# Two batches of expert 0's rows selected on the chip, one batch's gate scores moved behind the last values, scatters regrouped, and wide idle products

**Profile.** One profiled execution on the slowest core, in us unless ns is written; L12 is line 12 of the kernel. 1 busy time (PEld: TensorE's weight loads), 2 busy tenths in 40 slices (PEclk: granted clock), 3 DMA queues, 4 the chain that ended last, 5 costly groups with the idle time before them and its releaser, 6 DMA issues. The chain is left out here.

```text
span 1004.5 us, 16986 instructions
## 1 busy us (share of the span) xinstructions
PE 917.0 (91%) x5640; PEld 723.9 (72%) x5640; DVE 602.7 (60%) x1950; ACT 488.5 (49%) x879; POOL 439.0 (44%) x416
## 2 busy tenths in 40 slices
PE   7899999998679999999992888899999879999997
PEld 5566767765579999999991555566666468888886
DVE  6677798977544444434443778587787336363535
ACT  7266666664114443433445155566667444333332
POOL 5453444427543323323334446346353554534333
PEclk9899999999779999999996999899999799999999
DMA  5443222201224333333104573453421010202211
GB/s 196 145 174 131 75 77 93 74 28 53 89 83 129 106 136 115 115 136 132 45 37 136 194 230 100 133 165 102 161 88 32 2 53 1 95 28 90 75 42 43
DMA packets 51965, 98.90 MB, mean 98 GB/s; under 512 B 7579, under 2 KB 23835, under 8 KB 51766
## 3 DMA queue, kind: packets, MB, share of 16 engines
q1 hardware_dynamic: 48822, 89.62, 26.5%
q0 software_dynamic: 3072, 8.39, 2.6%
HBM read 61.63 MB, written 36.36 MB: 98 GB/s over the span
## 5 line engine op out<-in xcount | busy, mean ns | idle before, releaser
L885 ACT ACTIVATE a_probs<-a_ps_b 128x512 f32<-128x512 f32 x240 | 142.1, 602 | 73.5 <-PE a_ps_b L961 68.7
L528 POOL TENSOR_SCALAR_AFFINE_SELECT a_probs<-a_probs 128x512 f32<-128x512 f32 x128 | 80.9, 649 | 142.9 <-ACT a_probs L885 142.7
L2025 PE MATMUL exp_ps_o<-w_both,exp_h_hi 128*128 128x512 f32 x320 | 115.8, 402 | 0.0
L961 PE MATMUL a_ps_b<-a_q_st,a_k_st 104*128 104x256 f32 (+3 forms) x384 | 107.7, 344 | 5.6 <-ACT a_probs L885 3.3
L1247 DVE CUSTOM_DVE_ANT_0 a_masked_s<-a_ps_a,a_mask_f 128x512 f32<-128x512 f32 (+1 forms) x128 | 76.6, 621 | 34.8 <-PE a_ps_a L942 27.0
L1938 ACT ACTIVATE exp_h_hi<-shared 128x320 fp32r<-128x320 f32 x128 | 54.3, 440 | 86.9 <-PE shared L2008 86.4
L942 PE MATMUL a_ps_a<-a_k_st,a_q_st 96*128 96x512 f32 (+1 forms) x192 | 90.5, 487 | 6.3 <-DVE a_nmax L1247 5.3
L1247 DVE CUSTOM_DVE_ANT_0 a_masked_s<-shared,a_mask_f 128x512 f32<-128x512 f32 (+1 forms) x128 | 76.6, 620 | 31.7 <-PE shared L942 29.4
L2171 POOL TENSOR_TENSOR dense_h_lo<-dense_mixed,dense_h_hi 128x512 fp32r<-128x512 f32 x40 | 53.2, 1330 | 97.0 <-ACT dense_h_hi L2236 97.0
L961 PEld LDWEIGHTS a_ps_b<-a_q_st,a_k_st 104*128 104x128 f32 x384 | 73.6, 199 | 29.4 <-ACT a_probs L885 16.3
L1982 DVE SCALAR_TENSOR_TENSOR exp_h_lo<-shared,exp_h_hi 128x320 fp32r<-128x320 f32 x128 | 61.4, 490 | 55.5 <-ACT exp_h_hi L1938 54.1
(11 more groups left out here) (311 smaller groups left out, 2236.4 us busy)
## 6 DMA issues: line engine op xcount, KB each, us to landing
w_raw<-in_m_w SPq DMA_DIRECT2D x16, 1024.0 KB, 5.3
scratch<-a_hi SPq DMA_DIRECT2D x24, 512.0 KB, 2.9
dense_mix_rows<-mix_rows SPq DMA_DIRECT2D x9, 768.0 KB, 6.2
scratch<-a_lo SPq DMA_DIRECT2D x24, 256.0 KB, 3.0
a_q_st<-scratch SPq DMA_DIRECT2D x64, 96.0 KB, 2.2
a_k_st<-scratch SPq DMA_DIRECT2D x64, 96.0 KB, 2.3
exp_rows<-dispatched SPq DMA_DIRECT2D x9, 640.0 KB, 3.9
dispatched<-kept_sub SPq DMA_DIRECT2D x9, 512.0 KB, 2.8
```

What stands on the lines that cost most here:

```text
L528: nc.gpsimd.affine_select(out=blocks, in_=blocks, compare_op=ALU.is_ge, fill=0.0, base=0, pattern=[[0, HPG], [1, P]], channel_multiplier=- ...
L885: nc.scalar.activation(probs[:, k, :], ps_b[k % B_BANKS][:, :], ACT.Exp, scale=scale).then_inc(exps, 1)
L961: last = nc.tensor.matmul(ps[:, at:at + wd], k_st[t % STACKS][0:TAIL, h, j * P:(j + 1) * P], q_st[t % STACKS][0:TAIL, h // PER_TILE, j * P ...
L2025: nc.tensor.matmul(bank[:, :], h[0][:, f, rows_at], w2["both"][:, f, :, :].rearrange("p k d -> p (k d)"), start=(f == 0), stop=False, skip ...
```

**Timings so far.**

| | before |
|---|---|
| time, median of 3 | 995.89 us |
| time of the profiled execution | 1006.31 us |
| its span | 1004.5 us |
| busy: PE, DVE, ACT, POOL | 917.0, 602.7, 488.5, 439.0 us |
| PE busy, tenths, slices 9 to 13 (about 226 to 352 us) | 9 8 6 7 9 |
| granted PE clock, tenths, the same slices | 9 7 7 9 9 |
| last rank product (rk) of batch 2; of batch 3 | 257.15; 278.94 us |
| end of PE's work in the seam; of POOL's last scatter in it | 290.82; 291.15 us |
| first work of the expert phase, on ACT; its first real product, on PE | 294.96; 297.73 us |
| POOL's four scatters there, from and to (1.28 us apart) | 295.76 to 300.58 us |
| POOL's subtraction for the lower part of the second weights | 306.23 to 310.86 us |

**Computes.**

```python
# x: 4 batches x 512 tokens x 256
x = x + layernorm(attention_rope(layernorm(x), ...))     # 16 heads of 16
x = x + layernorm(moe(layernorm(x), Wg, w1, w2))
...
def moe(x, Wg, w1, w2):                                  # 2048 tokens, 8 experts, 640 places in each
    probs = softmax(xr @ Wg)
    gate_vals, expert_idx = top_k(probs, 2)
    pos = (running count of earlier choices of the same expert)
    kept = pos < 640
    dispatched[e, pos] = xr[token]                       # for every kept choice
    h = relu(einsum('ecd,edf->ecf', dispatched, w1))
    expert_out = einsum('ecf,efd->ecd', h, w2)
    out = (sum of the two experts' rows of each token, weighed by gate_vals)
```

**Modification.** It selects batch 2 as well as batch 3 for expert 0 on the chip, so that only batches 0 and 1 must be scattered before expert 0's rows are loaded. Batch 2's gate scores move from behind the last step into it, and its choice and counts with them. The load's products (`first_of_memory`) and those of batch 2's first tile now stand between the gate scores and the ranks of batch 3. DVE takes the lower parts of batch 3 from POOL, and ACT takes its normed rows from DVE. Tile 13's scatters move into the expert phase, where they now wait for the first two hidden products. The runs of 36 and 6 small identity products become 1 to 3 products of 512 columns.

```diff
@@ -43,6 +43,12 @@
+def keep_busy(nc, ps, ident, cols, count):
...
+    for _ in range(count):
+        nc.tensor.matmul(ps[:, 0:SEQ], ident[:, :], cols, start=True, stop=True)
...
@@ -165,6 +171,7 @@
+LATE = 13
...
@@ -275,8 +282,8 @@
-        final = [("lg", 2, 0)] + final[0:2] + [("rk", 2, 0)] + final[2:]
-        final = final + [("rt", last, 0), ("rt", last, 1), ("lg", last, 0), ("rk", last, 0)]
+        put(("lg", 2, 0), 17, 5, 17, 8)
+        final = final[0:2] + [("rk", 2, 0)] + final[2:] + [("rt", last, 0), ("rt", last, 1), ("lg", last, 0), ("rk", last, 0)]
...
@@ -377,10 +384,15 @@
-            one_hot = [spare[i // 3][:, i % 3 * CAP:(i % 3 + 1) * CAP] for i in range(TPB)]
-            last_rows = [[spare[1 + k][:, CAP + i * D:CAP + (i + 1) * D] for i in range(TPB)] for k in range(2)]
+            chip_rows = [[[spare[b][:, (k * TPB + i) * D:(k * TPB + i + 1) * D] for i in range(TPB)] for k in range(2)]
+                         for b in range(2)]
+            HALF = CAP // 2
+            halves = [spare[2][:, m * HALF:(m + 1) * HALF] for m in range(6)]
+            halves += [a[:, 0:HALF] for a in hi + lo] + [a[:, 0, 0:HALF] for a in q_st[0:2]]
+            row_bias = sb("row_bias", [P, TPB])
...
+            bias_ready, tile_added = sem("bias_ready"), sem("tile_added")
...
@@ -502,7 +514,7 @@
             if rope:
...
-                sp.wait_ge(scattered, 16 * 2 * (TILES - TPB))
+                sp.wait_ge(scattered, 16 * 2 * 2 * TPB)
...
@@ -585,12 +597,12 @@
-            def scatter(n):
+            def scatter(n, choices=(0, 1)):
...
-                for k in range(2):
+                for k in choices:
...
@@ -601,10 +613,11 @@
-            def rows_lower(i):
...
-                pool.wait_ge(rows_hi, i + 1)
-                nc.gpsimd.tensor_tensor(last_rows[1][i], tile(sub, TILES - TPB + i), last_rows[0][i].bitcast(F32),
+            def rows_lower(b, i):
...
+                pool.wait_ge(rows_hi, (b - 2) * TPB + i + 1)
+                pool.wait_ge(ry_ready, b * TPB + i + 1)
+                nc.gpsimd.tensor_tensor(chip_rows[b - 2][1][i], tile(sub, b * TPB + i), chip_rows[b - 2][0][i].bitcast(F32),
...
@@ -694,18 +707,18 @@
             if rope:
+                slot_columns()
...
-                slot_columns()
-                for n in range(8, 11):
-                    scatter(n)
+                for i in range(TPB):
+                    rows_lower(2, i)
...
-                scatter(11)
+                pool.wait_ge(keep["first_rows"], 16)
+                scatter(8)
+                scatter(9, (0,))
...
-                for i in range(TPB):
-                    rows_lower(i)
-                pool.wait_ge(keep["first_rows"], 16)
-                for n in range(TILES - TPB, TILES - 2):
+                scatter(9, (1,))
+                for n in range(10, LATE):
...
@@ -792,9 +805,17 @@
             def rows_upper(i):
...
-                act.wait_ge(ry_ready, TILES - TPB + i + 1)
-                act.wait_ge(pv_done, 3 * STEPS)
-                nc.scalar.copy(last_rows[0][i], tile(sub, TILES - TPB + i)).then_inc(rows_hi, 1)
+                act.wait_ge(ry_ready, 2 * TPB + i + 1)
+                nc.scalar.copy(chip_rows[0][0][i], tile(sub, 2 * TPB + i)).then_inc(rows_hi, 1)
...
+            def rows_of_last(i):
...
+                n = (BATCH - 1) * TPB + i
+                act.wait_ge(bias_ready, 1)
+                nc.scalar.activation(chip_rows[1][0][i], tile(x, n), ACT.Identity, bias=row_bias[:, i:i + 1],
+                                     scale=rstd[:, n:n + 1]).then_inc(rows_hi, 1)
+                nc.scalar.activation(tile(sub, n), tile(x, n), ACT.Identity, bias=row_bias[:, i:i + 1],
+                                     scale=rstd[:, n:n + 1]).then_inc(ry_ready, 1)
...
             def combine_scale(n):
...
@@ -912,15 +933,18 @@
+            if rope:
+                route_exp(2)
+                for i in range(TPB):
+                    rows_upper(i)
...
             if rope:
-                route_exp(2)
...
+                for i in range(TPB):
+                    rows_of_last(i)
...
-                for i in range(TPB):
-                    rows_upper(i)
...
@@ -1076,11 +1100,9 @@
-            HALF = CAP // 2
...
             def first_of_memory():
...
-                turn_identity(nc, ps_b[1], ident, 6)
...
@@ -1091,19 +1113,19 @@
-            def first_of_chip():
...
-                turn_identity(nc, ps_b[1], ident, 6)
-                for i in range(TPB):
-                    for half in range(2):
-                        pe.wait_ge(hot_e0, 2 * i + half + 1)
-                        for c in range(KC):
-                            for k, ready in ((0, rows_hi), (1, rows_lo)):
-                                pe.wait_ge(ready, i + 1)
-                                nc.tensor.matmul(first["banks"][2 * c + half][:, 0:HALF],
-                                                 last_rows[k][i][:, c * P:(c + 1) * P],
-                                                 one_hot[i][:, half * HALF:(half + 1) * HALF], start=False,
-                                                 stop=(i == TPB - 1 and k == 1), skip_group_check=True)
+            def first_of_chip(b, i):
...
+                for half in range(2):
+                    n = (b - 2) * TPB + i
+                    pe.wait_ge(hot_e0, 2 * n + half + 1)
+                    for c in range(KC):
+                        for k, ready in ((0, rows_hi), (1, rows_lo)):
+                            pe.wait_ge(ready, n + 1)
+                            last = nc.tensor.matmul(first["banks"][2 * c + half][:, 0:HALF],
+                                                    chip_rows[b - 2][k][i][:, c * P:(c + 1) * P],
+                                                    halves[(2 * n + half) % len(halves)], start=False,
+                                                    stop=(n == 2 * TPB - 1 and k == 1), skip_group_check=True)
+                last.then_inc(tile_added, 1)
...
@@ -1141,6 +1163,7 @@
+            FINAL_TURNS = {("ot", BATCH - 1, 0): 1, ("rk", 2, 0): 1, ("rt", BATCH - 1, 0): 3, ("lg", BATCH - 1, 0): 1}
...
             for T in range(STEPS + 2):
...
@@ -1175,15 +1198,19 @@
             for name in FINAL:
-                if name == ("rt", BATCH - 1, 0):
-                    turn_identity(nc, ps_b[1], ident, 36)
-                elif rope and name == ("out", BATCH - 1, 0):
-                    pe.wait_ge(exps, STEPS * PROBS)
-                    turn_identity(nc, ps_b[1], ident, 6)
+                if rope and name in FINAL_TURNS:
+                    if name == ("ot", BATCH - 1, 0):
+                        pe.wait_ge(exps, STEPS * PROBS)
+                    keep_busy(nc, ps_b[1], ident, mask_f[:, :], FINAL_TURNS[name])
+                if rope and name == ("rk", BATCH - 1, 0):
+                    first_of_memory()
+                    first_of_chip(2, 0)
...
             if rope:
-                first_of_memory()
-                first_of_chip()
+                for i in range(1, TPB):
+                    first_of_chip(2, i)
+                for i in range(TPB):
+                    first_of_chip(3, i)
...
@@ -1387,22 +1414,40 @@
-                if b == BATCH - 1:
-                    first_slots()
...
-            def first_slots():
...
-                at = slice(TILES - TPB, TILES)
+            def first_slots(b):
...
+                at = slice(b * TPB, (b + 1) * TPB)
...
-                for i in range(TPB):
+                dve.wait_ge(exps, STEPS * PROBS)
...
+            def rows_lower(b, i):
...
+                dve.wait_ge(rows_hi, (b - 2) * TPB + i + 1)
+                dve.wait_ge(ry_ready, b * TPB + i + 1)
+                nc.vector.tensor_tensor(chip_rows[b - 2][1][i], tile(sub, b * TPB + i), chip_rows[b - 2][0][i].bitcast(F32),
+                                        ALU.subtract).then_inc(rows_lo, 1)
...
+            def select(b, first_tile, end):
...
+                for i in range(first_tile, end):
...
-                        cols = slice(half * (CAP // 2), (half + 1) * (CAP // 2))
-                        nc.vector.tensor_scalar(one_hot[i][:, cols], columns[:, cols], slot_e0[:, i:i + 1], None,
-                                                ALU.is_equal).then_inc(hot_e0, 1)
+                        n = (b - 2) * 2 * TPB + 2 * i + half
+                        if n >= len(halves):
+                            dve.wait_ge(tile_added, (n - len(halves)) // 2 + 1)
+                        nc.vector.tensor_scalar(halves[n % len(halves)], columns[:, half * HALF:(half + 1) * HALF],
+                                                slot_e0[:, i:i + 1], None, ALU.is_equal).then_inc(hot_e0, 1)
...
+            def last_bias():
...
+                at = slice((BATCH - 1) * TPB, TILES)
+                dve.wait_ge(x_root, BATCH)
+                nc.vector.scalar_tensor_tensor(row_bias[:, :], mean[:, at], -1.0, rstd[:, at], ALU.mult,
+                                               ALU.mult).then_inc(bias_ready, 1)
...
```

(26 more changed lines are left out.)

**Outcome.** Change in run time: -0.65%.

The changed kernel takes 991.75 us (median of 7 runs, 986.95 to 992.42) against 995.92 us of the kernel before (7 runs, 994.90 to 997.67). The ratio is 0.9935, with a 95% interval from 0.9918 to 0.9953: faster by 4.7 to 8.2 parts in a thousand. In a later set of runs the same kernel took 986.74 us (4 runs) against 995.85 us (17 runs), ratio 0.9914, from 0.9891 to 0.9938. The two medians differ because the runs of the changed kernel fall into two groups, five at 991.23 to 992.42 us with a mean granted clock of 0.963 and six at 986.18 to 989.50 us with 0.967 to 0.973. The profiled execution took 992.42 us, its span is 990.7 us.

What follows compares the result with a forecast made beforehand. The prediction took the seam, a serial chain at a low granted clock, as the bound; 0.5 + 0.9 + 1.7 + 2.2 - 0.5 = 4.8 us gained gave 991.1 us, range 987.0 to 996.3.

Steps and rivals of the forecast that it cites:

- the serial chain: The seam was taken as a serial chain at a low granted clock that nothing overlaps.
- POOL's root: Variance ready at 265.65, root taken at 266.69 behind a scatter; POOL free then in the new order: 0.9 us gained.
- The projection: Ahead of the output projection PE no longer waits for batch 2's ranks, ACT already being late: 0.5 us gained.
- The scores: Gate scores took 3.55 us; if the wide products raise the clock before them, 1.7 us gained.
- Behind the scores: PE's stretch from the gate scores to its end: 15.15 us becomes about 12.9 at the high clock, 2.2 us gained.
- The second weights: Expert phase: two more scatters and the later start push POOL's subtraction from 306.2 to about 308: 0.5 us lost.
- The other side, a low clock: Clock stays low through scores and load's products, transposes and projection delayed, second weights stalled: about 998 us; slower 0.10.
- the forecast's 0.6 us lost there: Behind the gate scores, 0.6 us lost instead of 2.2 us gained if the clock stays low.
- the forecast's premise: Nothing overlaps the seam, so what leaves it leaves the whole time.

**Why the prediction was right, and where its parts were not.**

The forecast was 991.1 us, 4.8 us faster; measured were 991.75 us, and 986.74 us in a second set. The direction and the serial chain held; that the size came so close in the first set was partly luck, as the parts show. They are set against a second profile of the kernel before (994.35 us, near its median of 996.37, where the first profile had taken 1006.31); each line of the table is the time from the last step's value products to the mark, in that profile and in the first one of the changed kernel.

| mark | before, us | after, us | gained up to it |
|---|---|---|---|
| output projection starts | 10.04 | 9.54 | 0.5 |
| variance ready | 16.60 | 15.95 | 0.65 |
| POOL's root starts | 20.46 | 16.02 | 4.4 |
| gate scores end | 28.93 | 23.66 | 5.3 |
| PE's last product in the seam ends | 42.69 | 35.96 | 6.7 |
| experts' first work | 48.22 | 37.20 | 11.0 |
| experts' first real product | 51.27 | 39.63 | 11.6 |

- **Main cause.** Batch 2's rows of expert 0 no longer go through memory. So the load of those rows no longer waits for batch 2's scatters (it is issued at 258.06 us, where the second profile of before has 268.21), and POOL no longer has them to do in front of batch 3's serial chain. With batch 2 put back through memory, and with it its scatters in front of batch 3's roots, the kernel took 996.11 us, ratio 1.0004 to before (0.9984 to 1.0024): the whole gain is gone, though the wide products and the new order of products were kept. That kernel also pays for the new order, in which a late load holds back the ranks, and its root stood 5.1 us behind the variance, longer than in the kernel before, so it does not price the selection against the old order.
- **POOL's root: the step that was mis-sized.** The forecast gave the root in front of the scatters 0.9 us; it is worth 3.8 us in these traces (gain at the root 4.4 less 0.65). The figure came from an execution in which DVE and ACT stood still behind the last step, so that the variance came late and POOL's queue had run out before it took up batch 2's scatters. In the second profile the variance was ready at 259.07 us, but POOL still had three scatters to do, and the root began at 262.93, 0.02 us behind the end of the last of them. The Trainium skill, "Perfetto Trace Analysis", section "Tensor Engine Instruction (MATMUL, LD_WEIGHTS)", calls GPSIMD strict FIFO; this trace agrees, the root's input having stood ready for 3.86 us. With only the two roots moved ahead in the kernel before, it took 993.73 us (ratio 0.9975, 0.9958 to 0.9992), and PE then stood 5.19 us waiting for the load: half of the remedy moves the wait to the other half.
- **The projection** was put at 0.5 us and gained 0.5, but by another way than forecast. The forecast went by ACT's 7.38 us wait in the first profile, which the second does not have; there PE waited 2.30 us for batch 2's ranks. In the changed kernel these ranks still come before the projection, and PE waited 0.88 us for ACT and 0.45 us for DVE.
- **The scores** were put at 1.7 us through the clock. They took 1.91 us at a granted clock of 0.96 (mostly at 2.4 GHz) instead of 3.55 at 0.50 (1.2 GHz), but the wide product in front of them still ran when ACT was done at 265.17 us, and they began at 266.04: 0.8 us net from the root's mark to their end. That the wide products bring the clock is not shown: in the kernel before with only the roots moved ahead, and the narrow products in place, the scores took 2.03 us at 0.90.
- **Behind the scores** 2.2 us were forecast and 1.5 came: the stretch takes 12.30 us, where 12.9 had been worked out, but in the second profile the kernel before needed 13.76 and not 15.15.
- **The barrier was left out of the sum** and is worth 4.3 us in these traces. Before, POOL's last scatter ended 1.7 us behind PE, and the first work followed 3.82 us later. Now POOL is done 3.5 us ahead of PE, and the first work follows PE by 1.24 us. Tile 13's place makes up only 1.1 us of it: with that tile's scatters put back the gap behind PE was 2.31 us, where it had been 5.53 in the kernel before. That kernel took 989.50 us, between the changed kernel's two medians.
- **The second weights** were put at 0.5 us lost; PE waits 0.7 us for them.
- **The other side, a low clock,** did turn up: with the wide products kept and tile 13's scatters put back, the scores and the loaded rows ran at a granted clock of 0.50, and the kernel still took 989.50 us. Behind the scores PE then needed 14.94 us, 1.2 more than the 13.76 of the second profile of before; the forecast's 0.6 us lost there does not follow from its own figures, which give 0.35 (12.9 + 2.6 less 15.15). With the narrow products back the changed kernel took 991.86 us (ratio 0.9957, 0.9938 to 0.9976). So the wide products are not the main cause, and what they add was not resolved.

The parts add to 11.6 us, more than the 4.2 us between the first medians and the 9.1 us between the later ones. So the forecast's premise, that what leaves the seam leaves the whole time, did not hold one for one: from the second profile of before to the two of the changed kernel the experts' first real product came 9.8 and 9.7 us earlier, but the spans are only 1.9 and 7.5 us shorter. Most of the difference lies in the second attention, whose code did not change: it took 243.25 us in that profile of before, and 251.15 and 245.65 us in the two of the changed kernel. The forecast came close in the first set because a root and a barrier counted too low stood against this longer stretch; that is luck. How the later stages fall out in each timed execution was not recorded, so the rest of the difference stays open.

**What to carry to other kernels.**

When a chain ends in a short operation on an engine that also issues long runs of scatters, look up when its input was ready, not only when it ran: three scatters, one each 1.28 us, held a root of 1.07 us back by 3.86 us here. Moving work ahead in such a queue pays fully only if what waits for the scatters is not needed either; here the early root alone gave about 2 us, and the changed kernel, with root and load early, 4.2 us in one set of runs and 9.1 us in the other. And where the profiled execution is 10 us longer than the timed median, take a second profile before a wait in it is given a price.

**What the runs showed of the hardware that was not expected.**

- In eight traces the first work behind the barrier starts 3.81 to 3.84 us behind POOL's last scatter or 1.21 to 1.31 us behind PE's last product, whichever is later. The Trainium skill, "Perfetto Trace Analysis", section "DMA Instruction — SWDGE (GPSIMD)", says that such a scatter's record ends when its descriptors are generated, not when the data has moved. That would fit a longer gap behind a scatter, but no run here separates the two.
- The second attention, with unchanged code, took 243.3 to 251.2 us in eight traces; the kernel before alone took 251.1 and 243.3. Two executions of the changed kernel were 5.5 us apart in it, with a granted clock of 0.65 (most of it at 1.2 GHz) against 1.00 (2.4 GHz) in its last 19 to 24 us.
- PE was busy without a pause through the scores and the loaded rows (8.7 us) in one trace and stayed at a granted clock of 0.50 (1.2 GHz); in two others, with the same program there, those stretches were granted 0.92 to 1.00 (mostly or wholly at 2.4 GHz).
